# The stages outside the attentions and deep pipelines, taken phase by phase over four units

## What was changed

The per-unit loops are gone and their bodies are written out. Each of these stages takes one norm for all four units (`quad_...`), with the means on two banks in turn, all variances in one bank, one square root and one reciprocal for the 16 columns, and an early Sqrt that asks for its table. Then the bodies follow one another on banks used in turn, with scratch for each unit. MoE's routing is done once for the 16 tiles; chan's square moves from VectorE to ScalarE; forget's products and decays move from VectorE to GpSimd, and a copy and an addition in it are dropped; time reads its output bank straight into the residual. The addition behind a deep stage and the last store go unit by unit.

```diff
-            return bass.ds(b * T, T)
+            return slice(b * T, (b + 1) * T)
...
-        def chan_pe(pe, u, n, k, b):
-            pe.wait_ge(g.unit_done, u)
-            ln_pe(pe, n, x[:, unit(b)])
-            pe.wait_ge(cm.cm_mixed, 2 * k + 2)
-            nc.tensor.matmul(bank(0), w.cm_wr[:, :], cm_r, start=True, stop=True).then_inc(cm.cm_r_ready, 1)
-            nc.tensor.matmul(bank(1), w.cm_wk[:, :], cm_k, start=True, stop=True).then_inc(cm.cm_k_ready, 1)
-            pe.wait_ge(cm.cm_squared, k + 1)
-            nc.tensor.matmul(bank(2), w.cm_wv[:, :], cm_sq, start=True, stop=True).then_inc(cm.cm_v_ready, 1)
...
+        QUAD = 6144
+        top[0] = QUAD
+        qn_xc, qn_sq, qn_xn = new(NB, T), new(NB, T), new(NB, 1 + T)
+        BODY = top[0]
+        all_std, all_rstd, sqrt_first = (sb(name, [P, NB * TILES]) for name in ("all_std", "all_rstd", "sqrt_first"))
+        VAR_BANK = 5
+        def norm_bank(b):
+            return bank(6 + b % 2)
+        def now(b):
+            return qn_xn[:, b, 1:1 + T]
+        def prev(b):
+            return qn_xn[:, b, 0:T]
+        def quad_stats_pe(pe, u, q, after_deep=False):
+            for b in range(NB):
+                need = u if after_deep and b >= 1 else u - NB + b + 1
+                if need > 0:
+                    pe.wait_ge(g.unit_done, need)
+                if b >= 2:
+                    pe.wait_ge(qn.qn_centred, NB * q + b - 1)
+                nc.tensor.matmul(norm_bank(b), w.avg[:, :], x[:, unit(b)], start=True, stop=True).then_inc(qn.qn_mean_ready, 1)
+            for b in range(NB):
+                pe.wait_ge(qn.qn_squared, NB * q + b + 1)
+                for t in range(TILES):
+                    at = TILES * b + t
+                    last = nc.tensor.matmul(bank(VAR_BANK)[:, at:at + 1], qn_sq[:, b, t * P:(t + 1) * P], w.avg[:, 0:1],
+                                            start=True, stop=True)
+            last.then_inc(qn.qn_var_ready, 1)
+        def quad_spread_pe(pe, q, b):
+            if b == 0:
+                pe.wait_ge(qn.qn_rstd_ready, q + 1)
+            if b >= 2:
+                pe.wait_ge(qn.qn_normed, NB * q + b - 1)
+            for t in range(TILES):
+                at = TILES * b + t
+                last = nc.tensor.matmul(norm_bank(b)[:, t * P:(t + 1) * P], all_rstd[:, at:at + 1].broadcast_to([P, P]),
+                                        w.ident[:, :], start=True, stop=True)
+            last.then_inc(qn.qn_rstd_spread, 1)
+        def quad_act(act, q):
+            nc.scalar.activation(sqrt_first[:, 0:1], eps[:, :], ACT.Sqrt)
+            for b in range(NB):
+                act.wait_ge(qn.qn_centred, NB * q + b + 1)
+                nc.scalar.activation(qn_sq[:, b, :], qn_xc[:, b, :], ACT.Square).then_inc(qn.qn_squared, 1)
+            act.wait_ge(qn.qn_var_ready, q + 1)
+            nc.scalar.activation(all_std[:, :], bank(VAR_BANK)[:, 0:NB * TILES], ACT.Sqrt, bias=eps[:, :]).then_inc(qn.qn_std_ready, 1)
+        def quad_centre_dve(dve, q):
+            for b in range(NB):
+                dve.wait_ge(qn.qn_mean_ready, NB * q + b + 1)
+                nc.vector.tensor_tensor(qn_xc[:, b, :], x[:, unit(b)], norm_bank(b), ALU.subtract).then_inc(qn.qn_centred, 1)
+            dve.wait_ge(qn.qn_std_ready, q + 1)
+            nc.vector.reciprocal(all_rstd[:, :], all_std[:, :]).then_inc(qn.qn_rstd_ready, 1)
+        def quad_scale_dve(dve, q, b, dst):
+            dve.wait_ge(qn.qn_centred, NB * q + b + 1)
+            dve.wait_ge(qn.qn_rstd_spread, NB * q + b + 1)
+            nc.vector.tensor_tensor(dst, qn_xc[:, b, :], norm_bank(b), ALU.mult).then_inc(qn.qn_normed, 1)
...
+        CM_ORDER = [("r", 0), ("k", 0), ("r", 1), ("k", 1), ("v", 0), ("r", 2), ("k", 2), ("v", 1), ("r", 3), ("k", 3), ("v", 2), ("v", 3)]
+        RING = 5
+        def cm_bank(kind, b):
+            return bank(CM_ORDER.index((kind, b)) % RING)
+        def chan_bank_pe(pe, k, kind, b):
+            i = CM_ORDER.index((kind, b))
+            if i >= RING:
+                held, hb = CM_ORDER[i - RING]
+                pe.wait_ge({"r": cm.cm_r_done, "k": cm.cm_relu_done, "v": cm.cm_gated}[held], k + hb + 1)
...
+        def chan_pe(pe, u, q, k):
+            quad_stats_pe(pe, u, q)
+            for b in range(3):
+                quad_spread_pe(pe, q, b)
+            chan_in_pe(pe, k, 0)
+            quad_spread_pe(pe, q, 3)
+            chan_in_pe(pe, k, 1)
+            chan_value_pe(pe, k, 0)
+            chan_in_pe(pe, k, 2)
+            chan_value_pe(pe, k, 1)
+            chan_in_pe(pe, k, 3)
+            chan_value_pe(pe, k, 2)
+            chan_value_pe(pe, k, 3)
+        def chan_act(act, q, k):
+            quad_act(act, q)
+            for b in range(NB):
+                act.wait_ge(cm.cm_r_ready, k + b + 1)
+                nc.scalar.activation(cm_gate[:, b, :], cm_bank("r", b), ACT.Sigmoid).then_inc(cm.cm_r_done, 1)
+                act.wait_ge(cm.cm_k_ready, k + b + 1)
+                nc.scalar.activation(cm_relu[:, b, :], cm_bank("k", b), ACT.Relu).then_inc(cm.cm_relu_done, 1)
+                act.wait_ge(cm.cm_relu_done, k + b + 1)
+                nc.scalar.activation(cm_sq[:, b, :], cm_relu[:, b, :], ACT.Square).then_inc(cm.cm_squared, 1)
+        def chan_dve(dve, u, q, k, pads):
+            quad_centre_dve(dve, q)
+            nc.vector.memset(qn_xn[:, :, 0:1], 0.0).then_inc(qn.qn_padded, 1)
+            dve.wait_ge(qn.qn_padded, pads + 1)
+            for b in range(NB):
+                quad_scale_dve(dve, q, b, now(b))
+                dve.wait_ge(qn.qn_normed, NB * q + b + 1)
+                nc.vector.tensor_tensor(cm_d[:, b, :], now(b), prev(b), ALU.subtract).then_inc(cm.cm_diff, 1)
+                dve.wait_ge(cm.cm_diff, k + b + 1)
+                for mu, dst in ((w.cm_mu_r, cm_r), (w.cm_mu_k, cm_k)):
+                    nc.vector.scalar_tensor_tensor(dst[:, b, :], cm_d[:, b, :], mu[:, 0:1], prev(b), ALU.mult, ALU.add).then_inc(cm.cm_mixed, 1)
+            for b in range(NB):
+                dve.wait_ge(cm.cm_r_done, k + b + 1)
+                dve.wait_ge(cm.cm_v_ready, k + b + 1)
+                nc.vector.tensor_tensor(cm_out[:, b, :], cm_bank("v", b), cm_gate[:, b, :], ALU.mult).then_inc(cm.cm_gated, 1)
+                dve.wait_ge(cm.cm_gated, k + b + 1)
+                nc.vector.scalar_tensor_tensor(x[:, unit(b)], cm_out[:, b, :], 0.5, x[:, unit(b)], ALU.mult, ALU.add).then_inc(g.unit_done, 1)
...
+        def swiglu_pair_pe(pe, q, k, b, j):
+            i = HBLK * b + j
+            if j == 0:
+                pe.wait_ge(qn.qn_normed, NB * q + b + 1)
+            if i >= 2:
+                pe.wait_ge(sw.sw_gated, HBLK * k + i - 1)
+            at = 2 * (i % 2)
+            nc.tensor.matmul(bank(at), gate_w[:, j * P:(j + 1) * P], now(b), start=True, stop=True).then_inc(sw.sw_gate_ready, 1)
+            nc.tensor.matmul(bank(at + 1), up_w[:, j * P:(j + 1) * P], now(b), start=True, stop=True).then_inc(sw.sw_up_ready, 1)
+        def swiglu_down_pe(pe, u, k, b, j):
+            i = HBLK * b + j
+            if j == 0 and b >= 1:
+                pe.wait_ge(g.unit_done, u + b)
+            pe.wait_ge(sw.sw_gated, HBLK * k + i + 1)
+            last = nc.tensor.matmul(bank(4), down_w[:, j, :], sw_h[:, i, :], start=(j == 0), stop=(j == HBLK - 1))
+            if j == HBLK - 1:
+                last.then_inc(sw.sw_down_ready, 1)
+        def swiglu_pe(pe, u, q, k):
+            quad_stats_pe(pe, u, q)
+            quad_spread_pe(pe, q, 0)
+            quad_spread_pe(pe, q, 1)
+            for b in range(NB):
+                for j in range(HBLK):
+                    swiglu_pair_pe(pe, q, k, b, j)
+                    if b == 0 and j < 2:
+                        quad_spread_pe(pe, q, 2 + j)
+                    if b >= 1:
+                        swiglu_down_pe(pe, u, k, b - 1, j)
             for j in range(HBLK):
+                swiglu_down_pe(pe, u, k, NB - 1, j)
...
+        def moe_pe(pe, u, q, k):
+            quad_stats_pe(pe, u, q)
+            for b in range(NB):
+                quad_spread_pe(pe, q, b)
+            for b in range(NB):
+                moe_logits_pe(pe, q, b)
+            moe_experts_pe(pe, k, 0)
+            moe_gates_pe(pe, k, 0)
+            moe_gates_pe(pe, k, 1)
+            for i in range(ROWS):
+                if i + 1 < ROWS:
+                    moe_experts_pe(pe, k, i + 1)
+                if i in (1, 2):
+                    moe_gates_pe(pe, k, i + 1)
+                if i % TILES == 0:
+                    moe_bias_pe(pe, u, k, i // TILES)
+                moe_turn_pe(pe, k, i)
...
+        def moe_dve(dve, u, q, k):
+            quad_centre_dve(dve, q)
+            for b in range(NB):
+                quad_scale_dve(dve, q, b, now(b))
+            moe_route_dve(dve, k // NB)
+            for i in range(ROWS):
+                a, n = 2 * (i % 2), TILES * k + i
+                dve.wait_ge(mo.moe_experts_ready, n + 1)
```

(246 more changed lines are left out.)

363 lines of the change are left out of this document (172 added, 191 removed).

## The computation

```python
def _layernorm(x, axis=-1, eps=1e-05):
    m = jnp.mean(x, axis=axis, keepdims=True)
    v = jnp.var(x, axis=axis, keepdims=True)
    return (x - m) / jnp.sqrt(v + eps)
...
    x = x + 0.5 * _L0_ffn_ref(_layernorm(x, axis=-1), ...)   # moe: 8 experts, top 2
    x = x + _L0_attn_ref(_layernorm(x, axis=-1), ...)        # mqa
    x = x + 0.5 * _L0_ffn_ref(_layernorm(x, axis=-1), ...)   # moe
    x = x + 0.5 * _L1_ffn_ref(_layernorm(x, axis=-1), ...)   # chan: sigmoid(xr Wr) * (relu(xk Wk)^2 Wv), token-shifted mixes
    x = x + _L1_attn_ref(_layernorm(x, axis=-1), ...)        # rope
    x = x + 0.5 * _L1_ffn_ref(_layernorm(x, axis=-1), ...)   # chan
    x = x + 0.5 * _L2_ffn_ref(_layernorm(x, axis=-1), ...)   # swiglu, hidden 384
    x = x + _L2_attn_ref(_layernorm(x, axis=-1), ...)        # forget: linear attention with decay over 4 steps
    x = x + 0.5 * _L2_ffn_ref(_layernorm(x, axis=-1), ...)   # swiglu
    x = x + 0.5 * _L3_ffn_ref(_layernorm(x, axis=-1), ...)   # deep: 6 layers of local attention and FFN
    x = x + _L3_attn_ref(_layernorm(x, axis=-1), ...)        # time: scan with decay
    x = x + 0.5 * _L3_ffn_ref(_layernorm(x, axis=-1), ...)   # deep
```

## Baseline

| quantity | value |
|---|---|
| time, median of 3 | 5148.71 us (5138.65 to 5152.85) |
| profiled execution: its time (span) | 5148.7 us |
| busy: TensorE, VectorE, ScalarE, GpSimd | 4508.2 (88%), 3456.9 (67%), 2317.0 (45%), 3075.1 us (60%) |
| moe, twice | 11.6 to 137.7 us, 476.0 to 602.5 us |
| chan, twice | 602.5 to 681.6 us, then about 1084 to 1163 us |
| swiglu, twice | about 1163 to 1238 us, 1401 to 1477 us |
| forget | about 1238 to 1316 us (inputs), 1316 to 1401 us (outputs) |
| norms ahead of the deep stages | about 1477 to 1513 us, 3373 to 3410 us |
| time | about 3263 to 3373 us |
| deep, twice | about 1513 to 3263 us, 3410 to 5144 us |
| mqa, rope | about 138 to 476 us, 682 to 1084 us |

### Profiler output for the unedited kernel

One profiled execution on the slowest core, in us unless ns is written; L12 is line 12 of the kernel. 1 busy time (PEld: TensorE's weight loads), 2 busy tenths in 40 slices (PEclk: granted clock), 3 DMA queues, 4 the chain that ended last, 5 costly groups with the idle time before them and its releaser, 6 DMA issues.

```text
span 5148.7 us, 147111 instructions
## 1 busy us (share of the span) xinstructions
PE 4508.2 (88%) x66028; PEld 2555.2 (50%) x66028; DVE 3456.9 (67%) x4153; ACT 2317.0 (45%) x2523; POOL 3075.1 (60%) x1713
## 2 busy tenths in 40 slices
PE   6898689977468999999999999568999999999998
PEld 3444333333135555555555555235555555555554
DVE  4365536632437778778777776447877787888885
ACT  1242134433134555555555555234555555555553
POOL 0010000000019889888889997049988899998984
PEclk7699679976569999999999999669999999999999
DMA  2000000000001112111111111101111111112111
GB/s 71 1 1 1 0 0 1 1 0 0 0 22 32 30 29 55 29 51 32 52 29 53 31 29 33 44 9 29 33 51 30 35 49 30 54 29 55 30 32 29
DMA packets 78094, 144.43 MB, mean 28 GB/s; under 512 B 18728, under 2 KB 24944, under 8 KB 75824
## 3 DMA queue, kind: packets, MB, share of 16 engines
q1 hardware_dynamic: 77488, 135.23, 10.1%
HBM read 39.75 MB, written 1.05 MB: 8 GB/s over the span
## 4 chain that ended last, share of the span: by engine, by line
PE 47%; issue 23%; POOL 21%; DVE 7%; ACT 1%; DMA 0%; SPq 0%; DVEq 0%; POOLq 0%
POOL arena L1446 8%; PE psum L1033 8%; POOL arena L1439 6%; POOL arena L1452 5%; PE psum L1050 4%; PE psum L1064 4%; PE psum L1102 4%; PE psum L1083 4%; PE psum L1002 3%; PE psum L1148 3%; PE psum L1097 2%; PE psum L1142 2%; PE psum L524 2%; POOL rstd L1457 2%; PE psum L1016 2%
## 5 line engine op out<-in xcount | busy, mean ns | idle before, releaser
L1446 POOL TENSOR_TENSOR arena<-arena,minus_half 128x16 f32<-128x16 f32 x384 | 1131.9, 2948 | 32.0
L1439 POOL TENSOR_TENSOR arena<-arena 128x1024 f32<-128x1024 f32 x384 | 909.8, 2369 | 13.5 <-DVE arena L1324 13.5
L1452 POOL TENSOR_TENSOR arena<-arena 128x1024 f32<-128x1024 f32 x384 | 733.7, 1911 | 42.6
L1320 DVE TENSOR_TENSOR arena<-psum,arena 128x1024 f32<-128x1024 f32 x384 | 468.1, 1219 | 404.1 <-ACT arena L1202 404.1
L1462 POOL MEMSET arena<- 128x33 f32 x4 | 0.4, 128 | 995.3 <-DVE std L1686 995.3
L1208 ACT ACTIVATE arena<-psum 128x1024 f32<-128x1024 f32 x384 | 392.2, 1021 | 298.8 <-PE psum L1050 298.4
L1202 ACT ACTIVATE arena<-psum 128x1024 f32<-128x1024 f32 x384 | 392.3, 1022 | 246.5 <-PE psum L1033 243.4
L1324 DVE TENSOR_TENSOR arena<-psum,arena 128x1024 f32<-128x1024 f32 x384 | 466.8, 1215 | 54.1 <-PE psum L1050 54.1
L1050 PEld LDWEIGHTS psum<-w_ident,arena 128*128 128x128 f32 x3072 | 355.3, 141 | 281.9 <-issue 148.5
L1331 DVE TENSOR_REDUCE arena<-arena 128x16 f32<-128x1024 f32 x384 | 464.8, 1211 | 2.8
L1235 ACT ACTIVATE arena<-psum 128x1024 f32<-128x1024 f32 x192 | 196.7, 1024 | 580.7 <-PE psum L1064 580.7
(11 more groups left out here) (260 smaller groups left out, 7703.9 us busy)
## 6 DMA issues: line engine op xcount, KB each, us to landing
arena<-arena SPq DMA_DIRECT2D x672, 128.0 KB, 2.3
deep_wqkv<-in_deep_wqkv SPq DMA_DIRECT2D x6, 1536.0 KB, 7.1
arena<-in_deep_wqkv SPq DMA_DIRECT2D x6, 1536.0 KB, 7.2
arena<-arena SPq DMA_DIRECT2D x96, 64.0 KB, 2.5
deep_wo<-in_deep_wo SPq DMA_DIRECT2D x6, 512.0 KB, 7.5
arena<-in_deep_wo SPq DMA_DIRECT2D x6, 512.0 KB, 7.4
deep_w<-in_deep_w SPq DMA_DIRECT2D x6, 341.0 KB, 7.6
arena<-in_deep_w SPq DMA_DIRECT2D x6, 341.0 KB, 7.5
```

What stands on the lines that cost most here:

```text
L1320: nc.vector.tensor_tensor(turned[:, hs, :].rearrange("p h (a e) -> p h a e", a=2), swapped, sin, ALU.mult).then_inc(de.deep_rope_parts, 1)
L1439: nc.gpsimd.tensor_tensor(roped[:, hs, :], roped[:, hs, :], turned[:, hs, :], ALU.add).then_inc(de.deep_summed, 1)
L1446: nc.gpsimd.tensor_tensor(h_inv[a % 2][:, hs], h_inv[a % 2][:, hs], minus_half[:, :], ALU.pow).then_inc(de.deep_inv_ready, 1)
L1452: nc.gpsimd.tensor_tensor(roped[:, hs, :], roped[:, hs, :], over(h_inv[a % 2][:, hs], [P, LHEADS, LD]), ALU.mult).then_inc(de.deep_roped, 1)
```

## Timing with the edit

Faster: a run takes 7.6% less time than it did.

The changed kernel took 4757.85 us (median of 4 runs, 4746.57 to 4761.42) against 5149.99 us for the kernel before on the same chip. The ratio is 0.9242, with a 95% interval of 0.9227 to 0.9258; the gain is 392 us. The profiled execution's span is 4759.7 us.

The account below looks back on a forecast made before the run. Each changed stage was taken as set by its busiest engine behind one shared norm; the stages' savings summed to about 340 us, of which 330 were kept off 5,149, giving 4,819 us, 8 times in 10 between 4,765 and 4,890.

Parts of the forecast that it names:

- No engine is the limit in these stages: Stages outside deep pipelines and attentions, about 905 us: units walk one chain; chan's 79.1 us has 46.5 on TensorE.
- The denser stream holds TensorE near full clock: Changed stages: a 128x512 matmul takes about 1 us instead of 2.07; at half clock throughout, the gain is near 220.
- One shared norm costs about 15 us to the first unit and 19 to the last: Start of each changed stage: four units share the norm's waits, paid four times before; about 15 us to first, 19 last.
- TensorE stands at half clock at each stage's beginning: Start of each changed stage: the reason to keep 330 us of the summed gain of about 340.
- Chan 40 us, swiglu 55: Chan: norm, VectorE's mixes, tail, 40 against 79, 2 x 38; swiglu: norm, 36 matmuls, 55 against 76, 2 x 20.
- too long a tail: End of chan: a tail counted with norm and VectorE's mixes in the 40 us; not sized separately.
- MoE 84, forget 90: MoE: norm 19, routing 7, sixteen tiles at 3.2, ends: 84 against 126, 2 x 40; forget: 90 against 163, 73.
- Time 75: Time stage: VectorE's 43 us remain, 75 against 110, saving 35.
- Ten products moved to GpSimd help forget: Forget stage: ten products leave VectorE for GpSimd, one of three parts of its 73 us saving.
- The deep pipelines stay as they are: Deep pipelines, 3,470 us: nothing in the diff touches their steps, so they were left alone in the sum.
- 10% had been named as the risk: Deep pipelines: unrolled streams or a changed clock slow them by 10%, giving about 5,165 us; slower 0.02.
- its 5 us for the deep additions and the store: Split additions at the deep pipelines' ends and the split store: 5 us saved.

## Looking back

### Why the prediction was right in direction and too small

The main cause of the outcome: a unit's chain of short steps over three engines was walked four times with nothing beside it, and now four units walk it together, which also keeps TensorE at its higher clock. The plainest number is the norm alone, ahead of a deep stage: four norms took 35.3 and 36.9 us, one norm for four takes 13.4 and 15.0. There are ten such norms in the change. The whole kernel went from 5150 to 4758 us.

The forecast was 4,819 us, between 4,765 and 4,890; the median of 4757.85 lies 7 us below that range. What was said, point by point:

- *No engine is the limit in these stages.* Right. In the first chan stage TensorE was busy 46.5 of 79.1 us at 0.52 of full clock, afterwards 24.5 of 27.6 at 0.91.
- *The denser stream holds TensorE near full clock.* Right for moe, chan and swiglu (0.86 to 0.96 of full clock), less so for time (0.67) and forget (0.73); and a cause of its own. With nothing overlapped and only unread matmuls put into TensorE's gaps, the old kernel took 5068 us instead of 5141: 73 us, of which chan gave 17 in each of its two stages (79 to 62, 78 to 60) as a mean matmul inside it went from 2.07 to 1.12 us. The two durations stand nearly as the two levels of the clock, 1.2 and 2.4 GHz. The Trainium skill, "TensorE: Matmul & The Clock Gate", section "What's actually happening", says that a throttled clock is the default and that activity releases it. By that rule, the trace agrees: the granted clock in chan rose from 0.52 to 0.88 with the filled gaps.
- *One shared norm costs about 15 us to the first unit and 19 to the last, and TensorE stands at half clock at each stage's beginning.* This is the step that failed: the term of the norm was too large. Only the first moe stage, with nothing running before it, comes near: its first and last units are normalized 14 and 18 us after its first matmul. In the nine other stages the first unit is normalized 9.1 to 12.5 us after the stage before has ended, and the norms alone took 13.4 and 15.0 us for all four units. The sum had no term for the seam: in front of the first chan stage the means began 0.9 us before the last residual of moe ended, and in all nine VectorE's first subtraction stands within about 1 us of that end, against 2.2 us in the first stage. As to the clock, half was expected at each beginning; in the 2.5 us around it 1.00 was granted in five of the nine, and 0.50 to 0.69 in the others (first chan, second swiglu, time, the second norm alone). What the seam and what the clock took off the norm, no run separates.
- *Chan 40 us, swiglu 55.* Mis-sized for the same reason, and in chan also by too long a tail: behind the last unit's mixes VectorE took 6 us. The stages measured 27.6 and 26.5, and 46.7 and 47.6.
- *MoE 84, forget 90.* Near: 85.5 and 81.8, and 86.2. In moe VectorE is busy 62.4 of 81.8 us with durations known from before, so the norm's error was diluted.
- *Time 75.* Near, 68.6, by luck. It counted 43 us of VectorE's work, but the traces show 59.8 before and 55.2 after; the norm and the ends were put too long by more.
- *Ten products moved to GpSimd help forget.* Not borne out. With them back on VectorE, in one run, forget took 85.5 us against 86.2. On GpSimd a product takes some 1.4 us, and VectorE's operations with both inputs in SBUF stretch from 0.69 to between 1.2 and 1.65 beside it, while one that reads PSUM stays at 0.69. The Trainium skill, "SBUF — State Buffer", section "SBUF: two separate sides", calls the port pair of VectorE and GpSimd an exclusive lock that an operation with two SBUF inputs takes against a GpSimd operation reading SBUF. By that rule, the trace agrees with its 1.20 and 1.64 us. Of forget's 76 us, 46 were won in its input half (77.4 to 31.4), which got the shared norm, and 30 in its output half (85.2 to 54.8), where VectorE's idle time fell from 32 to 10 us: the sums of the next pair now run on TensorE ahead of their use. No run took these apart.
- *The deep pipelines stay as they are.* Nearly. Up to the last layer's end they took 1747.4 and 1730.9 us and then 1742.5 and 1759.2, 23 more together, or 0.7%, where 10% had been named as the risk. Without that the kernel would have been faster still.

The sum was short by more than its terms. The stage times that it names save about 350 us; they were entered, rounded down, as 341, and 330 were kept. Leaving aside its 5 us for the deep additions and the store, the same stages saved 407 us where these times give about 345. Of the 62 us between, the norm makes some 42, an estimate: 15 or 19 us in each of the ten stages, less what was measured to the first unit (to the last in moe and in the norms alone). Most of the rest is chan's tail.

How much is which? Filled gaps alone gave 73 of 392 us. That is what the clock was worth with the chain as it was; what it is worth in the changed kernel, where TensorE waits less, no run shows. With the bodies of chan and swiglu one after another again, the kernel took 4791 us, 33 more, and these stages gave back 43 (48.3 and 47.1 against 27.6 and 26.5, 47.9 and 48.2 against 46.7 and 47.6). So the overlap of bodies, with the clock that it keeps up, is worth 21 us a stage in chan and 1 in swiglu, whose matmuls fill TensorE anyway. A clean split of clock and overlap can't be read from these runs, as each raises the other. Moving work between engines gave 3 to 5 us in each chan stage in the one run that undid it, and nothing in forget. The early request for the root's table was not tried alone.

### What to carry to other kernels

Where a stage walks independent units through a chain over several engines, count what one pass of the chain costs beyond its busiest engine and share it: run each step for all units before the next. Look also across the seam: if a step waits for its own unit and not for the whole stage before, the stage starts in the other's tail. Before moving work off a busy engine, check whether the operations that stay lengthen beside it, as those with two SBUF inputs did here (0.69 to 1.65 us).

### What the runs showed of the hardware

In the deep stages TensorE stood idle longer among its small matmuls, and the profile shows nothing that it waited for. From the pages of the kernel before and of the changed one, TensorE's two groups: busy, mean ns, then idle before, with what ended most of it.

```profile
L1083 PE MATMUL psum<-arena 64*64 64x32 f32 x24576 | 408.8, 220 | 33.7 <-issue 33.6
...
L1002 PE MATMUL psum<-arena 64*32 64x64 f32 x24576 | 296.4, 224 | 65.8 <-issue 65.2
```

```profile
L1338 PE MATMUL psum<-arena 64*64 64x32 f32 x24576 | 416.7, 221 | 55.1 <-issue 55.0
...
L1257 PE MATMUL psum<-arena 64*32 64x64 f32 x24576 | 298.7, 225 | 74.6 <-issue 74.4
```

The idle time put down to "issue" rose from 98.8 to 129.4 us, and these are the same instructions. It is 124.8 with the bodies serial and 121.0 with the work put back, and 81.0 in the old kernel with filled gaps. So the three kernels with written-out stages have it, and the two with loops over the units don't. The loss sits in the second deep stage, 28 us, while the first is 5 us shorter; the idle time goes the same way (41.3 to 78.4 us, and 57.5 to 51.0). What in the instruction stream does it stays open; no run was made for it.
